# Gelu feed-forward without its clamp and over-4 term, dummy TensorE products at more places, the low-part matmul last in the down products, and moved scores, relus and weight split

### What is the reference?

```python
def pwlin_gelu_basic(x, mantissa_bits_in, mantissa_bits_out):
    xq = float2fix(x, mantissa_bits_in)          # round to 1/256
    y = jnp.interp(xq, _PWL_X, _PWL_Y)           # 33 points on [-4, 4]
    y = jnp.where(xq > 4.0, xq, jnp.where(xq < -4.0, 0.0, y))
    return float2fix(y, mantissa_bits_out)
h = float2fix(einsum('bsd,df->bsf', x, w1) + b1, 8)
h = float2fix(pwlin_gelu_basic(h, 8, 8), 8)
out = float2fix(einsum('bsf,fd->bsd', h, w2) + b2, 8)

x = x + tanh(g_xattn[i]) * attention_i(layernorm(x), ctx)
x = x + tanh(g_ffn[i]) * ffn_i(layernorm(x))     # i = 0..3
```

### Which lines change?

The third feed-forward loses the clamp to +-1024 (4 in units of 1/256) and the relu that was added for values over 4; the scaling by 256 goes into one more ACT pass ahead of the final rounding. TensorE gets dummy products at nine places of the program, seven of them in that feed-forward. The down products of the first, second and fourth feed-forward do the two matmuls that don't need the data's rest first, and wait for the rest only ahead of the third. In the last attention the first pair of transposed scores of batch 1 and their exponentials move ahead of the small products of that step. The split of the first feed-forward's weights moves from the fourth unit of layer 0's gather to the place before its first one-hots. The fourth feed-forward's gate for batch 1 moves behind two relus, and one layernorm of the third feed-forward moves by one tile.

```diff
+            def product_low_last(out, w_rest, w, r, r_rest, rest_ready, start=True, stop=True):
+                E.matmul(out, high(w_rest), high(r), start=start, stop=False)
+                E.matmul(out, w, high(r), start=False, stop=False)
+                pe.wait_ge(*rest_ready)
+                return E.matmul(out, w, r_rest, start=False, stop=stop)
...
                 last.then_inc(nT_done.sem, 1)
+                if (a, b) == (2, 1):
+                    pe.wait_ge(*nT_ready.after(a, b))
+                    scores_T(a, b, 0)
...
                 if a != 2:
                     project_q(a, 0)
+                keep_warm(6, 0)
                 for g in range(G):
                     spread_q(a, 0, g)
                 for u in range(NT * G):
                     scores(a, 0, u)
                     if u == 2:
+                        if a == 1:
+                            keep_warm(4, 2)
                         norm_center(s, 1)
...
             def ffn2():
-
+                keep_warm(8, 5)
                 norm_center(5, 1)
+                keep_warm(2, 5)
                 norm_var(5, 1)
+                keep_warm(8, 5)
                 ffn2_up(1)
                 kv_project(2, 1)
-                for j in range(4):
+                ffn2_down(0, 0)
+                for j in range(1, 4):
+                    keep_warm(6, 4)
                     ffn2_down(0, j)
+                keep_warm(8, 4)
                 norm_center(6, 0)
+                keep_warm(4, 4)
                 kv_spread(2, 1)
                 ffn2_down(1, 0)
                 norm_var(6, 0)
+                keep_warm(5, 0)
                 ffn2_down(1, 1)
...
     # ScalarE, third feed-forward
                 def rounded(m):
                     act.wait_ge(*sum_ready.after(b, j))
+                    link(A.activation(hq(b, j), hq(b, j), ACT.Copy, scale=256.0, bias=MAGIC))
                     A.activation(hq(b, j), hq(b, j), ACT.Copy, bias=-MAGIC).then_inc(h2_ready.sem, 1)
...
-                    link(A.activation(hq(b, j), hq(b, j), ACT.Relu, bias=refl[:, 3:4]))
-                    A.activation(hq(b, j), hq(b, j), ACT.Copy, bias=MAGIC).then_inc(over_ready.sem, 1)
-                    if m == 1:
-                        norm_rstd(5, 1)
                     if m == 7:
                         norm_rstd(6, 0)
                     if m:
                         rounded(m - 1)
+                    if m == 1:
+                        norm_rstd(5, 1)
...
     # VectorE, layer 0
+                weights0_rest()
                 one_hots(0)
                 for n in range(U):
                     weighted(n)
-                    if n == 3:
-                        weights0_rest()
                     if n + 1 < U:
                         one_hots(n + 1)
...
     # VectorE, third feed-forward: quantise
-                n, t = hq(b, j), qt(j)
+                n = hq(b, j)
                 link(V.tensor_scalar(n, n, MAGIC, -MAGIC, ALU.add, ALU.add))
-                link(V.tensor_scalar(t, n, -1024.0, 1024.0, ALU.max, ALU.min))
...
     # interpolate
-                link(V.scalar_tensor_tensor(d, d, -1.0 / 64, y01(j, 0), ALU.mult, ALU.add))
-                dve.wait_ge(*over_ready.after(b, j))
-                V.scalar_tensor_tensor(hq(b, j), d, 256.0, hq(b, j), ALU.mult, ALU.add).then_inc(sum_ready.sem, 1)
+                V.scalar_tensor_tensor(hq(b, j), d, -1.0 / 64, y01(j, 0), ALU.mult, ALU.add).then_inc(sum_ready.sem, 1)
```

More of the change, by code:

```diff
@@ L418, in bass_flamingo_gated_layers_kernel @@
         b2_ready = signal("b2_ready", 1)
-        over_ready = signal("over_ready", B, 4)
         sum_ready = signal("sum_ready", B, 4)
@@ L999, in attention @@
                 for n in range(0, H, 2):
-                    scores_T(a, 1, n // 2)
+                    if (a, n) != (2, 0):
+                        scores_T(a, 1, n // 2)
                     if a == 2 and n == 0:
@@ L1103, in down @@
                 def down(j):
-                    pe.wait_ge(*lo_done(lo0_v, lo0_p, b, j))
+                    pe.wait_ge(*(hg_ready.after(b, j - 1) if j else gelu0.after(b, 0)))
                     src = hid[:, 0, :] if j == 0 else hid2[:, j % 4, :]
                     c = slice(1152 + j * 128, 1152 + (j + 1) * 128)
-                    last = product(PSQ[6], F0("down")[:, j * 128:(j + 1) * 128], f0_hi[:, c], src, h_lo[:, j % 4, :],
-                                   start=j == 0, stop=j == 8)
+                    last = product_low_last(PSQ[6], F0("down")[:, j * 128:(j + 1) * 128], f0_hi[:, c], src, h_lo[:, j % 4, :],
+                                            lo_done(lo0_v, lo0_p, b, j), start=j == 0, stop=j == 8)
                     last.then_inc(*((out_done.sem, 1) if j == 8 else (dn0_done.sem, 1)))
@@ L1169, in down @@
                     e = n // 2
-                    pe.wait_ge(*lo_done(lo1_v, lo1_p, b, n))
+                    pe.wait_ge(*hh_ready.after(b, n))
                     if n % 2 == 0 and e >= 2:
                         pe.wait_ge(*yg_ready.after(0, b, e - 2))
-                    product(PSQ[4 + e % 2], F1("w2")[:, n * 128:(n + 1) * 128],
-                            f1_hi[:, 4096 + n * 128:4096 + (n + 1) * 128], hid2[:, n % 4, :], h_lo[:, n % 4, :],
-                            start=n % 2 == 0, stop=n % 2 == 1).then_inc(dn1_done.sem, 1)
+                    product_low_last(PSQ[4 + e % 2], F1("w2")[:, n * 128:(n + 1) * 128],
+                                     f1_hi[:, 4096 + n * 128:4096 + (n + 1) * 128], hid2[:, n % 4, :], h_lo[:, n % 4, :],
+                                     lo_done(lo1_v, lo1_p, b, n), start=n % 2 == 0, stop=n % 2 == 1
+                                     ).then_inc(dn1_done.sem, 1)
                 for n in range(16):
@@ L1254, in down @@
                     e, j = n // 4, n % 4
-                    pe.wait_ge(*lo3.after(b, n))
+                    pe.wait_ge(*relu3.after(b, n))
                     if j == 0 and e >= 2:
@@ L1259, in down @@
                         pe.wait_ge(*yg_ready.after(1, 0, 6 + e))
-                    product(PSQ[4 + e % 2], F3B("w2")[:, n * 128:(n + 1) * 128],
-                            f3_hi[:, 4096 + n * 128:4096 + (n + 1) * 128], hid2[:, n % 4, :], h_lo[:, n % 4, :],
-                            start=j == 0, stop=j == 3).then_inc(dn3_done.sem, 1)
+                    product_low_last(PSQ[4 + e % 2], F3B("w2")[:, n * 128:(n + 1) * 128],
+                                     f3_hi[:, 4096 + n * 128:4096 + (n + 1) * 128], hid2[:, n % 4, :], h_lo[:, n % 4, :],
+                                     lo3.after(b, n), start=j == 0, stop=j == 3).then_inc(dn3_done.sem, 1)
                 if b == 0:
@@ L1470, in shift_rows @@
                     inverse_sums(2, 0)
+                    probabilities(2, 1, 0)
+                    probabilities(2, 1, 1)
                     act.wait_ge(*o_norm.after(2, 0))
@@ L1528, in attention @@
                 for n in range(H):
-                    probabilities(a, 1, n)
+                    if a != 2 or n >= 2:
+                        probabilities(a, 1, n)
                     if n == 5:
@@ L1644, in ffn3 @@
             def ffn3(b):
-                if b:
-                    router(2, b)
                 for n in range(32):
+                    if b and n == 2:
+                        router(2, b)
                     act.wait_ge(*up3_done.after(b, n))
@@ L1700, in _ @@
             P.memset(refl[:, 2:3], 0.25 - MAGIC64 / 256)
-            P.memset(refl[:, 3:4], -1024.0)
             P.memset(refl[:, 7:8], -1e-9)
@@ L2376, in quantise @@
                     dve.wait_ge(*q2_ready.after((m - 1) // 4, (m - 1) % 4))
-                n, t = hq(b, j), qt(j)
+                n = hq(b, j)
                 link(V.tensor_scalar(n, n, MAGIC, -MAGIC, ALU.add, ALU.add))
-                link(V.tensor_scalar(t, n, -1024.0, 1024.0, ALU.max, ALU.min))
                 if m >= 4:
                     dve.wait_ge(*gelu2.after(0, m - 4))
-                link(V.tensor_scalar(floored(j), t, -31.5, MAGIC64, ALU.add, ALU.add))
-                V.scalar_tensor_tensor(qt(j), floored(j), MAGIC64, t, ALU.subtract, ALU.subtract
+                link(V.tensor_scalar(floored(j), n, -31.5, MAGIC64, ALU.add, ALU.add))
+                V.scalar_tensor_tensor(qt(j), floored(j), MAGIC64, n, ALU.subtract, ALU.subtract
                                        ).then_inc(q2_ready.sem, 1)
@@ L2410, in ffn2 @@
                         quantise(m + 2)
-                    if m == 0:
+                    if m == 1:
                         norm_scale(5, 1)
@@ L2430, in ffn3 @@
                         rest(h_lo[:, n % 4, :], hid2[:, n % 4, :], lo3.sem)
-                    if b and n < 3:
-                        router(2, b, 6, ((1,), (2, 3), (4,))[n])
+                    if b and 1 <= n < 4:
+                        router(2, b, 6, ((1,), (2, 3), (4,))[n - 1])
                     if n == 6:
```

### What does the profiler show before the change?

The page is one execution under the profiler, slowest core; times in us unless marked ns, Lnnn a source line. Parts: engine busy times, 40 slices in busy tenths (PEclk is TensorE's granted clock), DMA queues, the critical chain, the costliest instruction groups (busy, mean ns, idle before and its releaser), DMA issues.

```text
span 621.2 us, 7993 instructions
## 1 busy us (share of the span) xinstructions
PE 547.2 (88%) x2951; PEld 219.8 (35%) x2977; DVE 416.6 (67%) x793; ACT 299.7 (48%) x511; POOL 37.6 (6%) x56
## 2 busy tenths in 40 slices
PE   8979999898979999998996988873688899998996
PEld 3323344433334434333332323220243333343342
DVE  2883999869553556677776551689776467487667
ACT  3622333155635346434335545797544454653553
POOL 4000000023200000221221000000000000000000
PEclk9986999989899999998998899966799799999999
DMA  6694662057010000000000000000000000000000
GB/s 186 159 200 118 170 179 87 0 220 314 1 30 1 1 1 1 1 1 0 2 1 1 0 1 0 1 1 0 0 1 1 1 1 2 0 1 17 1 0 18
DMA packets 6201, 26.74 MB, mean 43 GB/s; under 512 B 1354, under 2 KB 2922, under 8 KB 4178
## 3 DMA queue, kind: packets, MB, share of 16 engines
q1 hardware_dynamic: 6162, 26.22, 14.4%
HBM read 25.53 MB, written 0.69 MB: 42 GB/s over the span
## 4 chain that ended last, share of the span: by engine, by line
PE 65%; DVE 19%; issue 6%; ACT 6%; DMA 2%; POOL 1%; DVEq 0%; POOLq 0%; ACTq 0%
PE ps L581 8%; PE ps L583 8%; PE ps L582 7%; PE ps L684 4%; PE ps L946 4%; PE ps L949 3%; PE ps L936 3%; PE ps L937 3%; PE ps L595 3%; DVE early L2076 3%; DMA work<-i_rows 2%; PE ps L881 2%; PE ps L605 2%; PE ps L1085 2%; PE ps L889 2%
## 5 line engine op out<-in xcount | busy, mean ns | idle before, releaser
L1759 DVE TENSOR_TENSOR work<-work 128x512 bf16<-128x512 f32 x96 | 66.2, 695 | 35.8 <-ACT work L1651 26.7
L1651 ACT ACTIVATE work<-ps,f_sb 128x512 f32<-128x512 f32 x64 | 43.3, 687 | 38.6 <-PE ps L583 38.6
L2076 DVE TENSOR_REDUCE early<-ps 128x4 f32<-128x308 f32 x96 | 40.7, 476 | 27.0 <-PE ps L889 17.3
L581 PE MATMUL ps<-xn,arena 128*128 128x512 bf16 x124 | 48.7, 393 | 1.6 <-DVE work L2340 1.2
L583 PE MATMUL ps<-xn,arena 128*128 128x512 bf16 x127 | 49.7, 391 | 0.1
L684 PE MATMUL ps<-work,early 78*32 78x512 bf16 x640 | 45.6, 405 | 4.5 <-DVE work L1856 4.1
L582 PE MATMUL ps<-xn_lo,arena 128*128 128x512 bf16 x127 | 48.6, 383 | 0.5 <-issue 0.3
L1482 ACT ACTIVATE work<-ps 77x512 f32<-77x512 f32 x64 | 34.6, 588 | 24.1 <-PE ps L937 24.0
L936 PE MATMUL ps<-work,early 128*77 128x512 bf16 x96 | 38.0, 396 | 2.9 <-ACT work L1468 2.7
L581 PE MATMUL ps<-work,arena 128*128 128x512 bf16 x93 | 36.5, 392 | 4.5 <-DVE work L1759 2.1
L1596 ACT ACTIVATE work<-ps 128x512 f32<-128x512 f32 x32 | 19.0, 597 | 41.8 <-PE ps L583 41.7
(11 more groups left out here) (344 smaller groups left out, 1036.2 us busy)
## 6 DMA issues: line engine op xcount, KB each, us to landing
work<-i_rows SPq DMA_DIRECT2D x20, 640.0 KB, 5.8
arena<-f3big SPq DMA_DIRECT2D x1, 4096.0 KB, 22.0
arena<-f SPq DMA_DIRECT2D x1, 3076.0 KB, 12.6
f_sb<-f SPq DMA_DIRECT2D x1, 1160.0 KB, 7.3
arena<-att SPq DMA_DIRECT2D x1, 772.5 KB, 7.5
early<-f SPq DMA_DIRECT2D x1, 514.5 KB, 12.7
x<-xT SPq DMA_DIRECT2D x2, 256.0 KB, 3.4
outT<-x SPq DMA_DIRECT2D x2, 256.0 KB, 2.0
```

Of the source, the lines that this page charges most:

```text
L581: E.matmul(out, w, high(r), start=start, stop=False)
L1651: A.activation(hid2[:, n % 4, :], PSQ[n % 4], ACT.Relu, bias=F3("b1")[:, n:n + 1]).then_inc(relu3.sem, 1)
L1759: ins = V.tensor_tensor(out, src, high(src), ALU.subtract)
L2076: V.tensor_reduce(nmx[:, b, t, HG * g:HG * g + HG], score_bank(b, u)[:, 0:HG * M].rearrange("p (h m) -> p h m", h=HG), AX.X, ALU.max, nega ...
```

### How long did it take before?

| what | value |
|---|---|
| median of 3 runs | 620.49 us |
| profiled execution, its time | 623.06 us |
| profiled execution, span | 621.2 us |
| granted TensorE clock, mean | 0.944 |
| TensorE (PE) busy | 547.2 us, 88% |
| VectorE (DVE) busy | 416.6 us, 67% |
| ScalarE (ACT) busy | 299.7 us, 48% |
| chain that ended last | PE 65%, DVE 19%, issue 6%, ACT 6% |

### Did it help?

The kernel now needs 3.3% less time.

The changed kernel took 601.73 us (median of 4 runs, 599.67 to 603.09), the kernel before 621.86 us beside it (median of 4 runs, 619.88 to 624.98). The ratio is 0.9669, with a 95% interval of 0.9615 to 0.9723: 20.1 us less, where 14 us had been forecast. The profiled executions are 599.67 us after and 623.06 us before, so they differ by more than the medians; the profiled execution of the changed kernel is the fastest of its four.

A forecast was written before the change was run, and what follows sets the result against it. It took VectorE to pace the third feed-forward, and late one-hots, half clock and spreading DMAs to limit layer 0. Terms of 6.5, 5, 1 and 1.5 us sum to 14: 620.5 - 14 = 606.5, said as 607 us, within 600 to 614.

The forecast's parts named there:

- Layer 0: Layer 0's gather: moving the weight split returns 2.1 us idle and part of some 6 us lost to half clock; 5 us.
- Third feed-forward: Third feed-forward, paced by VectorE: 8.1 us of its operations removed, 6.5 us counted because ScalarE and layernorm hand-overs pace it early.
- Last attention: Last attention, some 3.4 us lost to clock 0.79: moved scores fill only part of the gap before it; 1 us.
- The rest: Later waits in the down products, and a little clock in the second attention: 1.5 us together.
- The counter-case: Dummy products delay the residual chain, clock drops move to other gaps, layer 0's one-hots come late: 625 us; slower, chance 0.03.

### Why was the prediction right in direction and too small in size?

**Main cause.** The 20.1 us have two main sources: the half clock and the late one-hots of layer 0 that moving the weight split took away (7.8 us), and VectorE and ScalarE work taken out of the third feed-forward (5.2 us). These are the amounts by which the kernel slows down, by medians, when the one or the other is put back; the starts of the residual writes in the profiles give 7.3 us for layer 0 and 3.3 to 5.8 us for the third feed-forward. Taken as ratios to the kernel before beside each (0.9767 and 0.9726 against 0.9669), they are 6.1 and 3.5 us of 622, with intervals that overlap, so the sizes are good to about 2 us. The rest, some 7 us, was not pinned to one place: it is smaller waits, and stretches at half clock that the dummy products and the moved work take away in some executions and not in others. The parts overlap: taking out the nine groups of dummy products costs 4.4 us in two executions and 12 us in two others, undoing the three moves of order 5.8 us by median and 3 to 4 us in the two executions with the higher clock, and the four medians sum to more than 20 us.

**Layer 0: right in mechanism, too small.** The prediction said that the split's 2.54 us held up the one-hots, and that the idle time was followed by half clock; it counted 5 us. The profiles show 8.5 us: the first residual is written at 98.0 instead of 106.5 us. With the split put back it is written at 105.3 us, and with the split put back and ten dummy products in the gap at 99.95 us. So 1.9 us were the wait and 5.4 us the clock, each good to about 0.8 us, since in four kernels with the split at the head and full clock in layer 0 that write started between 97.2 and 98.0 us. The last 1.2 us go with a half-clock stretch of 13.6 us in the kernel before, where it was 10 us with only the split put back. The prediction took a discount because the spreading DMAs were near full share. They do hold back single units now (VectorE waits 1.2 to 1.3 us for one at 41.8 and at 44.9 us), but they had the room: from 46 to 50 us they moved 231 GB/s where it had been 248, while 44 matmuls were done for 30. This term, mis-sized by 3.5 us, is one of the two steps that failed.

**Third feed-forward: 6.5 us counted, 6.6 us in one execution, 4.1 to 4.9 us in three others.** The prediction took 8.1 us of removed VectorE operations and let 6.5 us show. The changed kernel's profile shows 6.6 us, which is partly luck. The stage's two halves, in us, measured from the third attention's last residual to this stage's residual of batch 0, and on to that of batch 1:

| kernel | first half | second half | stage |
|---|---|---|---|
| before | 27.05 | 18.04 | 45.09 |
| changed | 23.09 | 15.39 | 38.48 |
| changed, with the old arithmetic | 26.21 | 18.03 | 44.24 |
| changed, without the nine groups of dummy products | 25.37 | 15.57 | 40.94 |
| the same, with five dummy products in layer 0 | 25.25 | 15.57 | 40.82 |
| changed, with the weight split put back | 23.08 | 17.09 | 40.17 |
| the same, with ten dummy products in layer 0 | 23.08 | 17.09 | 40.17 |
| changed, with the three moves of order undone | 23.86 | 17.09 | 40.95 |

In the last three rows the code of this stage is the changed kernel's. Their second half took 17.1 us because the clock fell near its end, behind a wait of TensorE of 1.9 to 2.05 us: four matmuls of the down products then took 3.2 to 3.5 us instead of 1.9. The removed arithmetic is worth 4.15 us without the dummy products, and 3.3 to 5.8 us with them.

In the first half the dummy products gain 0.85 us with the old arithmetic and 1.5 to 2.3 us with the new. A reading that fits, though no run isolates it: while VectorE paces the stage, faster norm matmuls are hidden behind it; once its operations are gone, TensorE's norm matmuls at half clock stand in the way (a pair takes 2.1 instead of 1.1 us). The prediction gave the dummy products no share of their own here. In the second half they gained 0.2 us in one profile and went with a loss of 1.5 us in three.

The removed operations cost what the trace of the kernel before showed, 0.69 us for one with two tensors and 0.43 us for one with a tensor and constants. The Trainium skill, VectorE: DVE Perf Modes, section "The perf-mode tier table", gives the reason: on float32 in SBUF `tensor_scalar` runs at double rate and `tensor_tensor` does not. The trace agrees (0.43 and 0.69 us for 512 columns), and shows 0.69 us for `scalar_tensor_tensor` too. ScalarE's new rounding pass with constants takes 0.63 us and the relu with a bias column that went took 0.71 us. The Trainium skill, ScalarE: Activation LUTs, section "What ACT_TABLE_LOAD costs", puts an ACTIVATE with constants at 186 ns and one with such a bias column at about 280 ns, each plus 0.833 ns a column, an estimate of 0.61 and 0.71 us for 512 columns; the trace agrees.

**Last attention: counted 1 us, gained 2.4 us.** The prediction held that the moved scores fill only part of the gap. They do, from 1.28 to 0.68 us in the profiles. In the changed kernel's profile the clock also stayed up, and most of the 3.4 us lost to half clock came back. That part is luck: of the six profiled kernels with the moved scores, all with waits of about 0.68, 0.64 and 0.87 us there, the clock held in two, which gained 2.4 and 2.5 us, and fell in four, which gained 0.8 to 1.7 us. With the order undone the wait was 1.43 us, the clock in the stage 0.79, and the kernel lost 0.4 us there against the one before.

**The rest: counted 1.5 us, gained 6.0 us** (first feed-forward 2.0, second 0.5, third attention 2.4, last feed-forward 1.1 us). This is the other step that failed. The prediction put later waits in the down products and a little clock in the second attention at 1.5 us together. The second attention had full clock before already and gained 0.1 us. Of the first feed-forward's gain, 1.1 us in batch 1 went away when the moves of order were undone; the other 0.9 us is a stretch at clock 0.74 and 0.83 (153 to 161 us) that only the kernel before shows. The last feed-forward's is the order of the down products or of the gate: the gain was gone when all moves were undone. Of the third attention's 2.4 us, 0.5 us went away with the old arithmetic of the sub-layer behind it. The other 1.9 us stayed in all six kernels of the experiments: the kernel before had half clock from about 336 to 346 us, after waits of TensorE of 0.77, 1.82 and 0.25 us. In a kernel without the nine groups of dummy products the same waits stood there (0.76, 1.82 and 0.25 us) and the clock held. So no part of the change is shown to have gained these 1.9 us; they may be chance of the execution before.

**The counter-case** was that the clock drops would merely move to other gaps. That happens: without the nine groups of dummy products, two of four executions took 614 us instead of 606. The profiled one of them had layer 0's half clock although the split stood at the head (8.0 us lost), and a further stretch in the second attention (2.7 us lost), whose dummy products were gone. For the other one the mean clock (0.956, beside 0.953 for the profiled one and 0.966 and 0.969 for the two faster ones) suggests the same. Five dummy products in layer 0's gap left no execution near 614 us out of six. In the changed kernel itself the runs had mean clocks of 0.984 to 0.994, and the profiled one, at 599.67 us, is the one with the highest; it escaped both the drop at the third feed-forward's end and the one in the last attention.

### What carries over to other kernels?

Before pricing an idle gap of TensorE, look at the granted clock behind it: here a wait of 2.35 us was followed by 10 us at half clock (13.6 us in the kernel before) in a stage where TensorE was then busy without a break, and cost 7.3 us, of which the wait itself was 1.9. Work that nobody waits for yet (a weight split, a rounding) belongs where the waiting engine has not started, and a gap that can't be closed is worth a few dummy products. What dummy products pay depends on what else bounds the stage: in the first half of the third feed-forward they gained 0.85 us with VectorE's old work in place and up to 2.3 us once it was cut, so price them together with the other engines' work. And look at a stage in several profiles before crediting a gain: the same code here took 38.5 us in one execution and 40.2 us in two others.

### What did the runs show of the hardware?

- The clock fell after short gaps: in layer 0 after a wait of 2.35 us that followed one of 1.15 us, and in another execution after one of 1.39 us.
- The same instructions with nearly the same waits can keep or lose the clock. In layer 0 it held after 1.25 us and fell after 1.39 us. In the last attention, behind waits of about 0.68, 0.64 and 0.87 us, it held in two of six kernels and fell in four. Near the end of the third feed-forward, behind a wait of 2.05 us, it held in the changed kernel and fell in the one with the split put back and ten dummy products. At the start of the third attention, behind waits of 0.77, 1.82 and 0.25 us, it fell in the kernel before, and held behind 0.76, 1.82 and 0.25 us in a kernel without the nine groups. A single profile is not enough to say that a gap is harmless; the spread of the runs shows it (605.84 and 606.39 beside 613.94 and 614.22 us).
- In layer 0 before, the half clock lasted from about 42.6 to 56.2 us although TensorE was busy from 42.2 us on without a break.
- Over eleven executions of the kernel before, time followed the mean clock: 619.3 to 621.6 us at 0.957, 624.1 and 625.1 us at 0.944.
